# Rotary tables kept in the chip's memory, all made by VectorE, and weight pieces split eight steps ahead

### What does this kernel compute?

```
q, k, v = x@Wq.T (32 heads of 128), x@Wk.T, x@Wv.T (8 heads of 128)
q = rope(rmsnorm(q, q_norm_w), cache_seqlens + arange(128))
k = rope(rmsnorm(k, k_norm_w), cache_seqlens + arange(128))
keys, values = 512 gathered cache rows (masked past cache_seqlens) ++ the 128 new ones
out = softmax(q @ keys.T / sqrt(128)) @ values @ Wo.T
rope(t, pos): freqs = pos * inv_freq
    [t1*cos - t2*sin, t2*cos + t1*sin]     # t1, t2: the halves of a head
```

### Which lines change?

The rotary tables now live in xs until the end of attention, are read there by the rotation in every step, and are neither stored to device memory nor reloaded. VectorE makes all of them; GpSimd makes none. The transposed raw x moves from xs to y. The load of the residual x into xs moves from the start to behind the last rotation of a query. Weight pieces are split 8 steps ahead instead of 10, so the first such split falls in cycle 0 instead of cycle -2. On SyncE the stores of split rows 0 and 1 move behind those of rows 2 to 7, the two mask loads move ahead of the first weight pieces, and ScalarE waits for the mask's store before its first squares.

```diff
--- before.py
+++ after.py
@@ -30,7 +30,7 @@
 WQ0, WKV0, WO0 = 0, CH * REP * P, CH * REP * P + CH * 2 * P
 WCOLS = WO0 + REP * D_MODEL
 PIECE = WCOLS // NB
-AHEAD = 10
+AHEAD = 8
 
 
 PS_S = (0, 1024)
@@ -82,7 +82,6 @@
         return [sem(f"{name}{i}") for i in range(2)]
 
     x_scr = nc.dram_tensor("x_scr", (NB, P, 2 * D_MODEL), F32, kind="Internal").ap()
-    tab_scr = nc.dram_tensor("tab_scr", (NB, P, 4 * P), F32, kind="Internal").ap()
     mask_scr = nc.dram_tensor("mask_scr", (NB, KEYS), F32, kind="Internal").ap()
     k_rows = io["k_cache"].rearrange("p r h d -> (p r h) d")
     v_rows = io["v_cache"].rearrange("p r h d -> (p r h) d")
@@ -102,7 +101,6 @@
     k_raw = sb("k_raw", [P, 2, KBC, P])
     v_raw = sb("v_raw", [P, 2, KB, P])
     x_pk = sb("x_pk", [P, 2, 2, CH, P], F32R)
-    tab = sb("tab", [P, 2, 4, P])
     mask = sb("mask", [P, 2, KEYS])
     w_raw = sb("w_raw", [P, 2, PIECE])
     ms = sb("ms", [P, 8])
@@ -121,10 +119,10 @@
     len_f = sb("len_f", [NB, 2])
     tok = sb("tok", [P, 2])
 
-    page_in, len_in, norm_in, scr_tab, scr_mask = (sem(n) for n in ("page_in", "len_in", "norm_in", "scr_tab", "scr_mask"))
+    page_in, len_in, norm_in, scr_mask = (sem(n) for n in ("page_in", "len_in", "norm_in", "scr_mask"))
     x_in, scr_x, first_w = ([sem(f"{name}{i}") for i in range(NB)] for name in ("x_in", "scr_x", "first_w"))
     res_in = sem("res_in")
-    x_land, tab_land, mask_land, w_land = pair("x_land"), pair("tab_land"), pair("mask_land"), pair("w_land")
+    x_land, mask_land, w_land = pair("x_land"), pair("mask_land"), pair("w_land")
     k_land, v_land = pair("k_land"), pair("v_land")
     pool_pre, act_pre, dve_link, idx_sem, angles, tab_part = (
         sem(n) for n in ("pool_pre", "act_pre", "dve_link", "idx_sem", "angles", "tab_part"))
@@ -138,12 +136,15 @@
                          "dve_ot", "dve_v", "dve_w"))
     pool_ms, pool_r, pool_sum, pool_rope = (sem(n) for n in ("pool_ms", "pool_r", "pool_sum", "pool_rope"))
 
-    x_raw = xs[:, :]
+    x_raw = y[:, :]
     w0_raw = prob[:, :, :, :].rearrange("p a h k -> p (a h k)")
-    tables = y[:, :].rearrange("p (b f n) -> p b f n", b=NB, f=4)
+    tables = xs[:, :].rearrange("p (b f n) -> p b f n", b=NB, f=4)
 
     def flat(t, n=NB * P // 2):
         return t[:, :, :].rearrange("p a b -> p (a b)")[:, 0:n]
+
+    def is_split(n):
+        return NB <= n < STEPS
 
     def is_step(t):
         return 0 <= t < STEPS
@@ -224,38 +225,28 @@
         def packet(t):
             sp.dma_start(x_pk[:, t % 2, :, :, :].bitcast(F32), x_scr[t % NB]).then_inc(x_land[t % 2], 16)
 
-        def packet_tab(t):
-            sp.dma_start(tab[:, t % 2, :, :], tab_scr[t % NB]).then_inc(tab_land[t % 2], 16)
-
         def packet_mask(t):
             sp.dma_start(mask[:, t % 2, :], mask_scr[t % NB:t % NB + 1].to_broadcast([P, KEYS])).then_inc(mask_land[t % 2], 16)
 
         sp.wait_ge(mask_done, 2)
         sp.dma_start(mask_scr, sq[0:NB, :, :].rearrange("p a b -> p (a b)")).then_inc(scr_mask, 16)
-        sp.wait_ge(tab_done, 4)
-        sp.dma_start(tab_scr.rearrange("b p n -> p b n"), tables.rearrange("p b f n -> p b (f n)")).then_inc(scr_tab, 16)
-        for b in range(2):
-            sp.dma_start(x_scr[b].rearrange("p (a n) -> p a n", a=2), x_split(b).bitcast(F32)).then_inc(scr_x[b], 16)
-        piece(NB)
-        piece(NB + 1)
         sp.wait_ge(scr_mask, 16)
         for t in range(2):
             packet_mask(t)
+        sp.wait_ge(tab_done, 4)
+        piece(NB)
+        piece(NB + 1)
         for b in range(2, NB):
             sp.wait_ge(x_lo, b + 1)
             sp.dma_start(x_scr[b].rearrange("p (a n) -> p a n", a=2), x_split(b).bitcast(F32)).then_inc(scr_x[b], 16)
-        sp.dma_start(xs[:, :], io["x"]).then_inc(res_in, 16)
+        for b in range(2):
+            sp.dma_start(x_scr[b].rearrange("p (a n) -> p a n", a=2), x_split(b).bitcast(F32)).then_inc(scr_x[b], 16)
 
         for c in CYCLES:
-            if is_step(c + 1) and is_step(c + 3):
-                sp.wait_ge(dve_rq, c + 2)
-                if c < 0:
-                    sp.wait_ge(scr_tab, 16)
-                packet_tab(c + 3)
             if is_step(c) and is_step(c + 2):
                 sp.wait_ge(dve_low, 4 * c + REP)
                 packet_mask(c + 2)
-            if is_step(c + AHEAD + 2):
+            if is_split(c + AHEAD) and is_split(c + AHEAD + 2):
                 sp.wait_ge(act_w, split_of(c + AHEAD))
                 sp.wait_ge(dve_w, split_of(c + AHEAD))
                 piece(c + AHEAD + 2)
@@ -266,6 +257,8 @@
                 if c < 0:
                     sp.wait_ge(scr_x[c + 2], 16)
                 packet(c + 4)
+        sp.wait_ge(dve_rq, STEPS)
+        sp.dma_start(xs[:, :], io["x"]).then_inc(res_in, 16)
         sp.wait_ge(res_in, 16)
 
 
@@ -297,9 +290,6 @@
 
         pool.wait_ge(idx_sem, HK)
         gather(k_rows, k_raw, 0, k_land)
-        pool.wait_ge(norm_in, 48)
-        pool.wait_ge(act_pre, 2)
-        make_tables(pool, 0, P)
         for c in CYCLES:
             if is_step(c + 1):
                 pool.wait_ge(act_sq, c + 2)
@@ -478,6 +468,7 @@
             first_high(n)
         for b in range(2, NB):
             x_high(b)
+        act.wait_ge(scr_mask, 16)
 
         def square(h, src):
             return act.activation(sq[:, h, :], src, ACT.Square, accum_out=ms[:, h:h + 1])
@@ -522,7 +513,7 @@
                 if c == 1:
                     act.wait_ge(scr_x[5], 16)
                 hi(v[:, c % 2, 0, :, :], v_raw[:, c % 2, :, :], act_v)
-            if is_step(c + AHEAD):
+            if is_split(c + AHEAD):
                 act.wait_ge(w_land[c % 2], landed(c + AHEAD) - landed(NB) + 16)
                 if c + AHEAD in (NB + 6, NB + 7):
                     act.wait_ge(scr_x[c + AHEAD - NB], 16)
@@ -614,17 +605,16 @@
             first_low(n)
         x_low(1)
         dve.wait_ge(act_pre, 2)
+        make_tables(dve, 0, P)
         make_tables(dve, 2, 2 * P)
         dve.wait_ge(tab_part, 8)
         for i in (1, 3):
             dve.tensor_scalar(tables[:, :, i, 0:half], tables[:, :, i, 0:half], -1.0, None, ALU.mult).then_inc(tab_done, 2)
         dve.wait_ge(tab_done, 4)
-        for b in range(2):
-            link(dve.tensor_copy(tab[:, b, :, :], tables[:, b, :, :]))
 
         def rope(t, heads, first, n, src):
             def table(i, lo_, hi_):
-                return tab[:, t % 2, i:i + 1, lo_:hi_].to_broadcast([P, n, hi_ - lo_])
+                return tables[:, t % NB, i:i + 1, lo_:hi_].to_broadcast([P, n, hi_ - lo_])
             dve.tensor_tensor(ra[:, heads:heads + n, :], src, table(first, 0, P), ALU.mult)
             dve.tensor_tensor(rb[:, heads:heads + n, 0:half], src[:, :, half:P], table(first + 1, 0, half), ALU.mult)
             return dve.tensor_tensor(rb[:, heads:heads + n, half:P], src[:, :, 0:half], table(first + 1, half, P), ALU.mult)
@@ -647,8 +637,6 @@
                                              accum_out=low[:, c % 2, h:h + 1]).then_inc(dve_low, 1)
 
             if turn:
-                if c >= 1:
-                    dve.wait_ge(tab_land[(c + 1) % 2], landed(c - 1))
                 need(dve, pool_sum, c + 1)
                 dve.wait_ge(act_vn, c + 2)
                 rope(c + 1, 0, 0, 1, ps[:, PS_K:PS_K + P].rearrange("p (h d) -> p h d", h=1)).then_inc(dve_rk, 1)
@@ -667,7 +655,6 @@
                     dve.wait_ge(dve_y, c - 2 - NB + 1)
                 cols = y[:, (c - 2) % NB * D_MODEL:((c - 2) % NB + 1) * D_MODEL]
                 if c - 2 < NB:
-                    dve.wait_ge(scr_tab, 16)
                     dve.tensor_copy(cols, ps[:, PS_O:PS_O + D_MODEL]).then_inc(dve_y, 1)
                 else:
                     dve.tensor_tensor(cols, cols, ps[:, PS_O:PS_O + D_MODEL], ALU.add).then_inc(dve_y, 1)
```

### What did one profiled run look like?

How to read it: one execution, slowest core, us unless ns; L and a number is a source line. 1 busy time by engine, 2 the same in 40 slices (tenths; PEclk the granted TensorE clock), 3 DMA queues, 4 the chain that set the end, 5 groups by cost and what they waited for, 6 DMA issues and landing times. The chain is left out here.

```text
span 1927.8 us, 27317 instructions
## 1 busy us (share of the span) xinstructions
PE 1787.3 (93%) x9657; PEld 1534.9 (80%) x9657; DVE 1250.8 (65%) x2490; ACT 887.4 (46%) x2200; POOL 846.8 (44%) x835
## 2 busy tenths in 40 slices
PE   2799999999999999999999987996899967998998
PEld 2688888888888888888888875885888855877876
DVE  6788888888888888888888865644433335323322
ACT  3566666666666666666655543523100014322321
POOL 4777777777776777776777722200000002000000
PEclk8899999999999999999999988998699978997997
DMA  6633333333333333333332204412201030210210
GB/s 224 226 111 113 121 113 121 119 103 122 116 117 121 103 121 119 114 120 112 111 101 93 84 22 157 175 66 87 88 22 65 0 136 33 82 49 17 82 54 22
DMA packets 68453, 191.02 MB, mean 99 GB/s; under 512 B 15168, under 2 KB 15808, under 8 KB 64240
## 3 DMA queue, kind: packets, MB, share of 16 engines
q1 hardware_dynamic: 50576, 144.50, 21.7%
q0 software_dynamic: 17760, 45.02, 8.1%
HBM read 181.06 MB, written 8.41 MB: 98 GB/s over the span
## 5 line engine op out<-in xcount | busy, mean ns | idle before, releaser
L333 PE MATMUL att_ps<-att_w,att_x_pk 128*128 128x512 f32 (+1 forms) x1536 | 304.4, 348 | 45.3 <-DVE att_w L559 20.0
L458 ACT ACTIVATE att_pt<-att_ps 128x512 fp32r<-128x512 f32 x320 | 191.3, 598 | 307.2 <-PE att_ps L349 307.1
L559 DVE TENSOR_TENSOR att_pt<-att_ps,att_pt 128x512 fp32r<-128x512 f32 x320 | 220.8, 690 | 132.6 <-ACT att_pt L458 132.4
L333 PEld LDWEIGHTS att_ps<-att_w,att_x_pk 128*128 128x128 f32 x1536 | 239.6, 192 | 73.8 <-issue 36.0
L295 POOL DMA_INDIRECT att_v_raw<-in_v_cache,att_idx_all x256 | 261.6, 1022 | 77.9 <-issue 77.9
L342 PE MATMUL att_ps<-att_kt,att_qt 128*128 128x320 f32 x1536 | 287.0, 322 | 3.3 <-DVE att_qt L559 2.4
L355 PE MATMUL att_ps<-att_pt,att_v 128*128 128x512 f32 x960 | 279.8, 399 | 3.5 <-DVE att_pt L559 3.5
L295 POOL DMA_INDIRECT att_k_raw<-in_k_cache,att_idx_all x256 | 250.5, 979 | 72.1 <-issue 68.5
L342 PEld LDWEIGHTS att_ps<-att_kt,att_qt 128*128 128x128 f32 x1536 | 226.3, 189 | 4.0 <-DVE att_qt L559 2.6
L499 ACT ACTIVATE att_prob<-att_prob,att_low 128x640 f32<-128x640 f32 x256 | 211.2, 825 | 21.9 <-DVE att_low L644 21.9
L644 DVE CUSTOM_DVE_ANT_0 att_prob<-att_ps,att_mask 128x640 f32<-128x640 f32 x256 | 208.3, 814 | 0.5 <-PE att_ps L342 0.5
(11 more groups left out here) (296 smaller groups left out, 2654.5 us busy)
## 6 DMA issues: line engine op xcount, KB each, us to landing
att_x_pk<-x_scr SPq DMA_DIRECT2D x62, 512.0 KB, 3.9
att_mask<-mask_scr SPq DMA_DIRECT2D x64, 320.0 KB, 3.6
att_w_raw<-in_w_all SPq DMA_DIRECT2D x56, 320.0 KB, 2.9
att_tab<-tab_scr SPq DMA_DIRECT2D x62, 256.0 KB, 3.3
y<-in_w SPq DMA_DIRECT2D x20, 768.0 KB, 4.4
mid_m_raw<-in_mask SPq DMA_DIRECT2D x8, 1024.0 KB, 5.1
moe_e_raw<-in_w_exp SPq DMA_DIRECT2D x8, 1024.0 KB, 4.8
att_k_raw<-in_k_cache,att_idx_all POOLq DMA_INDIRECT x256
```

Of the source, the lines that this page charges most:

```text
L333: mm = pe.matmul(ps[:, out:out + n], x_pk[:, t % 2, a, k, :], weights(t, b, col + k * n, n), start=(i == 0 and k == 0), stop=(i == 2 and k ...
L458: act.activation(out, src, ACT.Copy).then_inc(done, 1)
L559: dve.tensor_tensor(out, src, high.bitcast(F32), ALU.subtract).then_inc(done, 1)
```

### How long did it take before?

| | |
|---|---|
| median of 3 runs | 1931.18 us (1926.47 to 1932.99) |
| profiled execution, its own time | 1929.61 us |
| its span | 1927.8 us |
| mean granted TensorE clock | 0.953 |
| busy in the span: PE, DVE, ACT, POOL | 1787.3 us (93%), 1250.8 (65%), 887.4 (46%), 846.8 (44%) |
| load of one row's tables | x62, 256.0 KB, 3.3 us from issue to landing |
| PE busy in 0 to 80 us, four stretches of 20 us | 0.00, 6.31, 11.97, 12.65 us |

### What did the forecast say?

The prediction took attention to be bound by TensorE from about 80 us on, so only the pipeline's filling counts: 17 us sooner at step 2, the first gap's 11 us contained in it. 1931 - 17 = 1914 us, range 1907 to 1922.

### Did it help?

New time over old: 0.9904, so faster.

| | median, us | runs, us |
|---|---|---|
| kernel before | 1930.73 | 4, 1926.47 to 1932.99 |
| changed kernel | 1911.49 | 4, 1911.26 to 1912.59 |

The ratio is 0.9904, with a 95% interval of 0.9886 to 0.9922: 19.2 us faster. The profiled span went from 1927.8 to 1909.5 us.

A forecast was written before the change was run, and what follows sets the result against it.

The forecast's parts named there:

- dropping the 62 table loads: Steady part of attention, from about 80 us: TensorE is always busy, so one table load less per step gains nothing.
- ScalarE's early weight piece: Pipeline fill: ScalarE waits until 37.97 us for a piece not needed for eight steps, delaying squares, rotation and next projection.
- the first gap: TensorE's idle 15.80 us ending at 42.15 us, before the projection of step 1; claimed to shrink by some 11 us.
- the tables on VectorE: Before the first rotation: four more products of 0.68 us or less end the tables at about 29 us, not 26.7.
- the first term: Fill before step 1: rotation starts near 29 us and projection near 31, some 11 us earlier.
- the packet of step 2 waits behind the residual load: Fill before step 2: packet lands at 66.82 us behind the 2 MB load issued at 51.64; moving that load frees it.
- the row 0 store: Fill before step 2: this store goes out last, near 40 us, and lands near 46; the packet must wait for it.
- Both of the prediction's estimates: Fill before step 2: row 0's store landing near 46 us and the packet's landing near 50 us.
- the first gap's gain is contained in the second's: Fill: the 11 us gained before step 1 are part of the 17 us gained before step 2, not added.
- the new landing: Fill before step 2: the packet lands near 50 us, 17 us before 66.82.
- a lower clock in the later blocks: Blocks after attention, 657 us of TensorE work: clock 0.88 instead of 0.91 costs 22 us, giving 1936; slower had chance 0.02.

### Why was the prediction right in the main, and which steps it missed?

The prediction said 1914 us, faster; measured were 1911.49 us against 1930.73, 19.2 us less. That it came within 3 us is in part luck: by the start of the next block 20.6 us were gained, 3.6 more than forecast, and the later blocks of the profiled execution gave back 2.3, for a reason that was not found. The main cause: attention is bound by TensorE once its pipeline is full, and the change fills it sooner, by taking away two waits of TensorE ahead of the second and third projections. These are the wait behind a weight piece that ScalarE takes too early, and the wait for the packet of step 2 (its split x, read back from device memory), which was queued behind the load of the residual x. The projection of step 1 started at 27.66 us instead of 42.15, that of step 2 at 47.74 instead of 66.82, and the next block 20.6 us sooner.

**That dropping the 62 table loads gives nothing in the steady part: right.** Between 200 and 600 us TensorE was busy for 400 us before and after, at a granted clock of 1.00. From the projection of step 3 to that of step 63 it took 1028.5 us before and 1028.2 after. The DMA share went from 0.37 to 0.33 and TensorE gained nothing by it. With the later split and the late load alone, all table reloads kept, the kernel already took 1915.75 us.

**That ScalarE's early weight piece makes the first gap: right.** ScalarE sat on that piece until 37.97 us, in program order ahead of the squares that the rotation needs. With weight pieces split eight steps ahead instead of ten, and nothing else changed, the projection of step 1 started at 29.64 us instead of 42.15.

**That the tables on VectorE cost 2.7 us and are the last thing the rotation waits for: wrong, with the wrong sign.** The prediction added four more products to VectorE's chain and had the tables ready at 29 us. They were ready at 24.8, 1.9 us sooner than before (last sign change at 24.00, 0.76 us for two). While GpSimd made its four products of 1.86 us, VectorE's five weight splits took 6.99 us; without GpSimd the same five took 3.76. Putting GpSimd's share back brought the 6.99 us back and the last product to 25.10 us. The split of x behind them fell from 1.76 to 0.69 us as well. So VectorE began its products 4.3 us sooner (18.99 us instead of 23.32), which paid for the 2.4 us of four more, and even the first projection could start at 17.89 us instead of 20.04. The Trainium skill's page "SBUF — State Buffer", section "Who interferes with whom", says that a VectorE instruction with two inputs in the on-chip memory contends with a GpSimd instruction that reads it. By that rule, the trace agrees: 6.99 against 3.76 us. The rotation itself started at 25.70 us, and what it waited for last (0.94 us) was ScalarE's copy of a projection result, made once the first projection had ended at 25.03 us; the tables were no longer last. So the first term was 14.5 us and not 11. On the total time GpSimd's share put back made no difference that was resolved (1911.01 us against 1911.49), though the last projection of attention came 2.5 us later with it: the parts behind it, unedited, were shorter by more in that profiled execution.

**That the packet of step 2 waits behind the residual load: right, and the row 0 store too.** With the late load alone the packet's wait fell from 9.42 to 2.35 us. In the changed kernel the load went out at 1100.45 us and landed in 8.0 us, long before the next block began at 1152.79: it was covered there, as the prediction said. In the changed kernel the packet went out at 43.28 us, as the prediction had it once row 0's store had landed (it said about 46), and its projection started at 47.74 (it said about 50). With rows 0 and 1 stored first it went out at 36.45 us and the kernel took 1904.23 us. Both of the prediction's estimates are 2 to 3 us late; it had also put the tables 4 us later than they came.

**That the first gap's gain is contained in the second's: right.** With the later split alone 12.5 us were gained at step 1 and 7.6 of them left at step 2, since the wait for the packet grew from 9.4 to 14.0 us. With the late load alone 6.5 us were gained at step 2; with both, 13.6. The parts almost add up there (7.6 + 6.5 = 14.1), and with both TensorE still waited 8.0 us for the packet: the DMA engines are then full (shares of 0.97 to 1.06) from 30 us until the packet is in.

**What the prediction left out: the table store and the order in the queue.** With the early piece and the early load gone but tables stored and reloaded, step 2 started at 53.23 us; in the changed kernel at 47.74. These 5.5 us come from the tables' move and the reordering: no 2 MB store, masks and weight pieces sent while the DMA engines were idle (share 0.82 instead of 0.00 between 24 and 27 us), tables 2 us sooner. The store added to the changed kernel delayed step 2 by only 1.0 us, so it is not all of it; the division is open. And 5.5 us is a balance: storing rows 0 and 1 last costs 3.6 us of it (with them first step 2 started at 44.17 us), so the tables' move with the rest of the reordering is worth 9.1 us there. The prediction took the new landing from the changed order as a whole, so its sum held this part without naming it.

**That a lower clock in the later blocks could eat the gain (22 us at a clock of 0.88): it did not happen.** The granted clock there was 0.91 before and after. Yet those blocks took 756.7 us instead of 754.4, in all eight profiled executions between 752.8 and 756.7 us, with none of them edited. That is where 2.3 us of the 20.6 went. The stretches that grew are one at half clock (25.6 to 26.2 us), the expert matmuls (175.4 to 176.8 us, clock 0.99 to 0.98), and one gather's wait (4.46 to 6.56 us); some others shrank. What sets this, chance or the earlier start, stays open.

### What carries over to other kernels?

Where the steady part is bound by TensorE, look at the fill: ask of each wait in the first microseconds whether the thing waited for is needed yet, since an engine's program order makes a prefetch for eight steps later block the step at hand. When such waits go, the DMA queue becomes the next limit, so order it by first use: what is consumed first goes out first, and a big load that is needed only at the end goes to the end. Before sharing small work with GpSimd, look at what VectorE is doing beside it: here the tables were ready 1.9 us later with the help than without it, and the total time was the same.

### What was not expected of the hardware?

GpSimd's work slowed VectorE's on operands in the chip's memory: five VectorE splits of 128x640 took 6.99 us beside GpSimd's products and 3.76 us without them, and a split of 128x512 took 1.77 us against 0.69.

TensorE's granted clock behind a wait counts in such a fill. The twelve 128x512 matmuls of a projection took 3.00 us at a granted clock of 1.00. Behind the wait for the packet they took 4.58 us in the changed kernel (wait 4.5 us; the granted clock was 0.50, that is 1.2 GHz, from 48 to 51 us), 4.91 us in the kernel before (wait 9.4 us) and 5.49 us with GpSimd's tables (wait 3.4 us). With rows 0 and 1 stored first, after a wait of only 1.1 us, they took 3.02 us, and as much with the late load alone, after 2.35 us. So with the stores reordered the shorter wait gave back 1.6 us (4.58 less 3.02) beside the wait itself; at the last projection of attention 4.7 of the 5.1 us were left.
